# Causal masks as row-tiled matmuls, and new unit orders for the first batch, the period and the last two batches

**Trace summary.** The page is one execution under the profiler, slowest core; times in us unless marked ns, Lnnn a source line. Parts: engine busy times, 40 slices in busy tenths (PEclk is TensorE's granted clock), DMA queues, the critical chain, the costliest instruction groups (busy, mean ns, idle before and its releaser), DMA issues.

```text
span 1068.9 us, 21191 instructions
## 1 busy us (share of the span) xinstructions
PE 988.5 (92%) x8418; PEld 703.3 (66%) x8418; DVE 743.6 (70%) x1005; ACT 576.4 (54%) x792; POOL 424.6 (40%) x643
## 2 busy tenths in 40 slices
PE   3189999999999999999999999999999999999961
PEld 2067677767677677767667676767767776767631
DVE  3566776878687776868677786878677686866611
ACT  2114665555655655565665655565565555656460
POOL 4012342534443442534344352534345253544341
PEclk9569999999999999999999999999999999999995
DMA  8201324252433315242433415242432415242212
GB/s 257 78 30 61 103 69 166 65 159 101 128 118 114 132 56 185 68 151 102 124 131 97 148 55 161 93 151 102 123 121 83 163 55 170 91 133 95 72 66 79
DMA packets 83412, 119.12 MB, mean 111 GB/s; under 512 B 10864, under 2 KB 41328, under 8 KB 83312
## 3 DMA queue, kind: packets, MB, share of 16 engines
q1 hardware_dynamic: 83312, 117.73, 33.8%
HBM read 37.49 MB, written 25.69 MB: 59 GB/s over the span
## 4 chain that ended last, share of the span: by engine, by line
PE 90%; DVE 3%; issue 3%; DMA 1%; ACT 1%; POOL 1%; SPq 0%; POOLq 0%; ACTq 0%; DVEq 0%
PE bank L176 44%; PE values L450 14%; PE bank L360 11%; PE bank L418 11%; PE bank L371 8%; PE bank L228 1%; DVE row_max L381 1%; DVE low_parts L554 0%; DMA probs<-wkT 0%; ACT probs L425 0%; DMA o_reciprocals<-scratch_r 0%; DVE x_in L218 0%; PE bank L387 0%; POOL x_again L521 0%; POOL o_compact L492 0%
## 5 line engine op out<-in xcount | busy, mean ns | idle before, releaser
L381 DVE TENSOR_REDUCE row_max<-bank 128x2 f32<-128x768 f32 (+3 forms) x352 | 387.4, 1121 | 110.1 <-PE bank L371 109.9
L425 ACT ACTIVATE probs<-bank 128x1024 f32<-128x1024 f32 x320 | 321.0, 1025 | 140.6 <-PE bank L418 139.2
L432 POOL TENSOR_SCALAR_AFFINE_SELECT probs<-probs 128x256 f32<-128x256 f32 (+1 forms) x448 | 193.3, 445 | 376.1 <-ACT probs L425 374.0
L319 POOL TENSOR_TENSOR h_lo<-h,h_hi 128x512 fp32r<-128x512 f32 x96 | 128.6, 1347 | 219.2 <-ACT h_hi L316 217.4
L450 PE MATMUL values<-probs,v 128*17 128x512 f32 (+3 forms) x2048 | 173.5, 440 | 3.8 <-POOL probs L432 2.1
L360 PE MATMUL bank<-k_stack,q_stack 64*128 64x128 f32 (+3 forms) x1024 | 154.7, 369 | 7.2 <-issue 4.2
L418 PE MATMUL bank<-q_stack,k_stack 64*128 64x512 f32 (+3 forms) x1024 | 139.0, 349 | 9.9 <-DVE row_max L381 3.0
L360 PEld LDWEIGHTS bank<-k_stack,q_stack 64*128 64x128 f32 x1024 | 80.9, 188 | 80.2 <-issue 49.1
L298 ACT ACTIVATE tanh<-bank 128x512 f32<-128x512 f32 x96 | 57.5, 599 | 126.1 <-PE bank L176 126.1
L418 PEld LDWEIGHTS bank<-q_stack,k_stack 64*128 64x128 f32 x1024 | 81.3, 185 | 65.6 <-issue 23.5
L176 PE MATMUL bank<-xt_hi,wg_hi 128*128 128x256 f32 x384 | 103.6, 302 | 5.1 <-issue 5.1
(11 more groups left out here) (97 smaller groups left out, 1617.8 us busy)
## 6 DMA issues: line engine op xcount, KB each, us to landing
k_stack<-qk_hi SPq DMA_DIRECT2D x64, 256.0 KB, 3.6
q_stack<-qk_hi SPq DMA_DIRECT2D x64, 256.0 KB, 2.9
scratch_o<-o SPq DMA_DIRECT2D x64, 256.0 KB, 2.0
x_in<-x SPq DMA_DIRECT2D x16, 512.0 KB, 3.9
k_stack<-qk_lo SPq DMA_DIRECT2D x32, 256.0 KB, 4.1
q_stack<-qk_lo SPq DMA_DIRECT2D x32, 256.0 KB, 3.0
o_compact<-scratch_o SPq DMA_DIRECT2D x32, 256.0 KB
o_reciprocals<-scratch_r SPq DMA_DIRECT2D x32, 256.0 KB
```

Source lines behind the costliest of these rows:

```text
L319: signal(e.tensor_tensor(r(HT[1][:, f:f + 2, :]).rearrange("p f s -> p (f s)"), HF[:, slot, :], HT[0][:, f:f + 2, :].rearrange("p f s -> p ...
L381: signal(e.tensor_reduce(rows, scores, axis=AX.X, op=ALU.max), "d_sm")
L425: signal(e.activation(PR[:, k % 4, :, :], both(banks), ACT.Exp, scale=SCALE_S), "d_ex")
L432: last = e.affine_select(out=diag, in_=diag, compare_op=ALU.is_ge, fill=0.0, base=0, pattern=[[0, many], [1, P]], channel_multiplier=-1)
```

**Timings so far.**

| what | before |
|---|---|
| median of 3 runs | 1070.58 us (1068.76 to 1071.45) |
| the profiled execution's own time | 1070.66 us |
| its span in the profile | 1068.9 us |
| PE (TensorE matmuls) busy | 988.5 us, 92% |
| DVE busy | 743.6 us, 70% |
| ACT busy | 576.4 us, 54% |
| POOL busy | 424.6 us, 40% |
| chain that ended last, by engine | PE 90%, DVE 3%, issue 3% |
| mask matmuls on that chain | 8% of the span |

**Computes.**

```python
def reference(x, Wq, Wk, Wv, Wo, w_gate, w_up, w_down):
    xn = _layernorm(x, axis=-1)
    q, k, v = proj(xn, Wq), proj(xn, Wk), proj(xn, Wv)       # 16 heads of 16
    scores = jnp.einsum('bhsd,bhtd->bhst', q, k)
    mask = jnp.triu(jnp.ones((S, S), dtype=bool), k=1)
    scores = jnp.where(mask, -jnp.inf, scores)
    attn = jax.nn.softmax(scores / sqrt(D), axis=-1)
    s = proj_back(jnp.einsum('bhst,bhtd->bhsd', attn, v), Wo)
    gate, up = xn @ (w_gate / 127).T, xn @ (w_up / 127).T
    g = _silu((jax.nn.silu(gate) * up) @ (w_down / 127).T)
    return x + s * g
```

**Patch.** The mask of a unit becomes four matmuls of 64 rows in place of two of 128: for the even and the odd head, in their own row groups, first the upper 64 queries with all 128 keys of the diagonal tile, then the lower 64 queries with its last 64 keys. Every unit order is new. In `HEAD` the first normalisation stands ahead of the splitting of weights, and `gu 0 0` to `gu 0 2`, both `v` units and the first scores stand ahead of the branch. `PERIOD` is cut at another place of the step, so that the first four `st` of the next batch stand at its end. `TAIL` now covers the last two batches, and spreads the last batch's FFN (`gu 1 ...`, `dn 1 ...`) over that batch's own attention, down to its end; before, it ran in the step ahead. A few waits are added that the new orders need.

```diff
@@ -51,42 +51,52 @@
 
 
 HEAD = table("""
-    wt 0 0, wt 0 1, la 0 0, lb 0 0, tr 0 0 5, qk 0 0 2, qk 0 1 6, ls 0 0, ls 0 1, qk 0 2 4, ls 0 2, sm 0 0 0, mk 0 0 0,
-    sm 0 1 4, mk 0 1 4, wt 0 2, wt 0 3, wt 0 4, wt 0 5, wt 0 6, fl 0 0, fl 0 1, if 0 0, gu 0 0 0, sm 0 2 2, sm 0 3 0,
...
+    la 0 0, lb 0 0, wt 0 0, tr 0 0 4, wt 0 1, wt 0 2, wt 0 3, qk 0 0 2, wt 0 4, qk 0 1 6, la 1 0, gu 0 0 3, ld 1 0, v 0 0 2,
+    qk 0 2 1, wt 0 5, gu 0 1 5, sm 0 0 5, wt 0 6, sm 0 1 3, mk 0 0 5, mk 0 1 3, ls 0 0, sm 0 2 1, mk 0 2 1, qk 0 3 0,
+    sm 0 3 1, mk 0 3 1, fl 0 0, v 0 1 3, sm 0 4 4, mk 0 4 4, ls 0 1, sm 0 5 0, gu 0 2 2, mk 0 5 0, sm 0 6 3, fl 0 1,
+    mk 0 6 3, sm 0 7 0, mk 0 7 0, sm 0 8 5, sm 0 9 2, hs 0 0, ls 0 2, hs 0 1, ls 0 3, hs 0 2, mk 0 8 5, if 0 0, mk 0 9 2,
+    gu 0 3 0, sm 0 10 3, mk 0 10 3, gu 0 4 5, sm 0 11 3, sm 0 12 1, mt 0 0 0, mk 0 11 3, mk 0 12 1, dn 0 0 5, hs 0 3,
+    sm 0 13 2, lb 1 0, mk 0 13 2, st 0 0 0, st 0 1 0, gu 0 5 5, tr 1 0 0, hs 0 4, st 0 2 2, sm 0 14 2, mk 0 14 2, sm 0 15 4,
...
+    hs 1 5""")
 
 PERIOD = table("""
-    st 0 0 5, od -1 1, mk 0 16 3, qk 1 0 2, st 0 1 0, st 0 2 4, qk 1 1 6, sm 0 17 0, st 0 3 4, sm 0 18 2, ls 1 0, mk 0 17 0,
-    mk 0 18 2, ls 1 1, or -1 1, pv 0 0, xr -1 0, sm 0 19 4, ob -1 1, sm 0 20 0, pv 0 1, st 0 4 2, mk 0 19 4, mk 0 20 0,
...
+    st 0 4 1, ls 1 0, sm 0 18 3, mk 0 18 3, sm 0 19 5, mk 0 19 5, pv 0 1, os -1 0, st 0 5 0, qk 1 2 3, ls 1 1, sm 0 20 0,
+    od -1 1, st 0 6 5, mk 0 20 0, or -1 1, dn 0 1 2, st 0 7 5, sm 0 21 3, pv 0 2, mk 0 21 3, ld 2 0, sm 1 0 0, mk 1 0 0,
+    ob -1 1, xr -1 0, st 0 8 5, pv 0 3, sm 1 1 3, on -1 1, mk 1 1 3, gu 1 0 5, mt 0 1 0, gu 1 1 3, sm 1 2 5, st 0 9 1,
...
+    mk 1 15 0, qk 2 0 4, st 1 2 5, sm 1 16 1, mk 1 16 1, qk 2 1 0, st 1 3 3, sm 1 17 5, mk 1 17 5, pv 1 0, hs 1 5""")
 
 TAIL = table("""
-    st 0 0 5, od -1 1, mk 0 16 3, st 0 1 0, st 0 2 4, sm 0 17 0, st 0 3 4, sm 0 18 2, mk 0 17 0, mk 0 18 2, or -1 1, pv 0 0,
...
-    op -1 1 2, pv 0 9, st 0 18 3, or 0 0, ob 0 0, zr 0 0, st 0 19 1, on 0 0, pv 0 10, pv 0 11, os 0 0, od 0 1, or 0 1,
-    xr 0 0, ob 0 1, on 0 1, os 0 1, op 0 0 4, op 0 1 2""")
+    os -1 0, ls 1 0, v 1 0 1, ls 1 1, sm 0 18 3, mk 0 18 3, od -1 1, st 0 4 1, pv 0 1, sm 0 19 5, mk 0 19 5, st 0 5 2,
+    sm 0 20 0, pv 0 2, mk 0 20 0, sm 0 21 5, mk 0 21 5, dn 0 1 4, or -1 1, st 0 6 5, gu 1 0 1, sm 1 0 5, st 0 7 3, mk 1 0 5,
...
+    st 1 10 2, od 1 0, st 1 11 0, os 0 1, st 1 12 5, st 1 13 2, st 1 14 0, or 1 0, pv 1 6, op 0 0 4, st 1 15 5, st 1 16 1,
+    pv 1 7, pv 1 8, st 1 17 5, st 1 18 2, ob 1 0, st 1 19 0, pv 1 9, op 0 1 6, pv 1 10, pv 1 11, os 1 0, gu 1 4 4, xr 1 0,
+    on 1 0, od 1 1, dn 1 0 1, hs 1 3, or 1 1, gu 1 5 5, hs 1 4, hs 1 5, zr 1 0, on 1 1, ob 1 1, os 1 1, dn 1 1 1, op 1 0 0,
+    op 1 1 3""")
...
         IDF = sb("identity", [P, P])
-        IDB = sb("identity_bf16", [P, P], BF16)
-        MASK = sb("causal_mask", [P, 4, P], BF16)
+        IDB = sb("half_identities_bf16", [P, 2 * P], BF16)
+        MASK = sb("causal_mask", [P, 4, P + 64], BF16)
...
         def u_v(en, e, beta, par, k, banks, prev):
             if en == "pe":
+                after(e, "d_xl", beta, 0)
                 weights_split(e, beta, "v")
...
         def u_gu(en, e, beta, par, k, banks, prev):
             half, pair = divmod(k, FT // 2)
             if en == "pe":
+                if k == 0:
+                    after(e, "d_xl", beta, 0)
...
@@ -366,10 +379,14 @@
             i, pairs = MAXIMA[k]
             keys, n, half = P * (i + 1), len(pairs), k // (len(MAXIMA) // 2)
             if en == "pe":
-                for m in banks:
-                    scores = PS[:, m, 0:n * keys].rearrange("p (n t) -> p n t", n=n)
-                    last = nc.tensor.matmul(scores[:, :, i * P:keys], IDB[:], MASK[:, 0:n, :], start=False, stop=True,
-                                            skip_group_check=True)
+                for upper in range(2):
+                    for parity, m in enumerate(banks):
+                        low = 64 * parity
+                        scores = PS[:, m, 0:n * keys].rearrange("p (n t) -> p n t", n=n)
+                        last = nc.tensor.matmul(scores[:, :, i * P + 64 * upper:keys],
+                                                IDB[low:low + 64, low + 64 - 64 * upper:low + 192 - 64 * upper],
+                                                MASK[low:low + 64, 0:n, low:low + P - 64 * upper], start=False, stop=upper == 1,
+                                                skip_group_check=True)
                 signal(last, "f_sm")
...
             elif en == "dve":
+                after(e, "d_g", beta, k)
                 after(e, "f_op", beta, k)
...
         def later_steps(en, e, users):
             step(en, e, 0, HEAD[BRANCH + 1:], users)
-            for b in range(1, B - 1):
-                step(en, e, b, [u for u in PERIOD if b + u[1] < B], users)
-            step(en, e, B - 1, TAIL, users)
+            for b in range(1, B - 2):
+                step(en, e, b, PERIOD, users)
...
-            for m in (IDF, IDB):
-                e.affine_select(out=m[:], in_=m[:], compare_op=ALU.not_equal, fill=1.0, base=0,
-                                pattern=[[-1, P]], channel_multiplier=1).then_inc(s_const, 1)
+            for m, first, n in ((IDF, 0, P), (IDB, 64, 2 * P)):
+                e.affine_select(out=m[:], in_=m[:], compare_op=ALU.not_equal, fill=1.0, base=first,
+                                pattern=[[-1, n]], channel_multiplier=1).then_inc(s_const, 1)
             e.affine_select(out=MASK[:], in_=MASK[:], compare_op=ALU.is_ge, fill=MASKED, base=0,
-                            pattern=[[0, 4], [-1, P]], channel_multiplier=1).then_inc(s_const, 1)
+                            pattern=[[0, 4], [-1, P + 64]], channel_multiplier=1).then_inc(s_const, 1)
```

More of the change, by code:

```diff
@@ L53 @@
 HEAD = table("""
-    wt 0 0, wt 0 1, la 0 0, lb 0 0, tr 0 0 5, qk 0 0 2, qk 0 1 6, ls 0 0, ls 0 1, qk 0 2 4, ls 0 2, sm 0 0 0, mk 0 0 0,
-    sm 0 1 4, mk 0 1 4, wt 0 2, wt 0 3, wt 0 4, wt 0 5, wt 0 6, fl 0 0, fl 0 1, if 0 0, gu 0 0 0, sm 0 2 2, sm 0 3 0,
-    mk 0 2 2, ld 1 0, mk 0 3 0, gu 0 1 5, qk 0 3 3, ls 0 3, v 0 0 2, sm 0 4 0, mk 0 4 0, sm 0 5 5, mk 0 5 5, sm 0 6 0,
-    mk 0 6 0, sm 0 7 2, hs 0 0, mk 0 7 2, sm 0 8 2, la 1 0, mk 0 8 2, gu 0 2 0, sm 0 9 5, hs 0 1, hs 0 2, mk 0 9 5,
-    sm 0 10 0, mk 0 10 0, lb 1 0, sm 0 11 5, sm 0 12 0, mk 0 11 5, mk 0 12 0, dn 0 0 2, gu 0 3 3, mt 0 0 0, gu 0 4 5, hs 0 3,
@@ L59 @@
[L59 to L68, removed]
@@ L69 @@
-    sm 1 15 0, mk 1 15 0, sm 1 16 3, os 0 0, hs 1 5""")
-PERIOD = table("""
-    st 0 0 5, od -1 1, mk 0 16 3, qk 1 0 2, st 0 1 0, st 0 2 4, qk 1 1 6, sm 0 17 0, st 0 3 4, sm 0 18 2, ls 1 0, mk 0 17 0,
-    mk 0 18 2, ls 1 1, or -1 1, pv 0 0, xr -1 0, sm 0 19 4, ob -1 1, sm 0 20 0, pv 0 1, st 0 4 2, mk 0 19 4, mk 0 20 0,
[L74 to L81, removed]
@@ L83 @@
-TAIL = table("""
-    st 0 0 5, od -1 1, mk 0 16 3, st 0 1 0, st 0 2 4, sm 0 17 0, st 0 3 4, sm 0 18 2, mk 0 17 0, mk 0 18 2, or -1 1, pv 0 0,
-    xr -1 0, sm 0 19 4, ob -1 1, sm 0 20 0, pv 0 1, st 0 4 2, mk 0 19 4, mk 0 20 0, dn 0 1 6, st 0 5 2, st 0 6 0, st 0 7 5,
-    sm 0 21 2, mk 0 21 2, pv 0 2, on -1 1, st 0 8 2, pv 0 3, mt 0 1 6, os -1 1, st 0 9 4, pv 0 4, st 0 10 5, op -1 0 4,
-    st 0 11 0, st 0 12 2, pv 0 5, od 0 0, st 0 13 5, pv 0 6, st 0 14 0, st 0 15 4, pv 0 7, st 0 16 3, pv 0 8, st 0 17 3,
-    op -1 1 2, pv 0 9, st 0 18 3, or 0 0, ob 0 0, zr 0 0, st 0 19 1, on 0 0, pv 0 10, pv 0 11, os 0 0, od 0 1, or 0 1,
-    xr 0 0, ob 0 1, on 0 1, os 0 1, op 0 0 4, op 0 1 2""")
+    la 0 0, lb 0 0, wt 0 0, tr 0 0 4, wt 0 1, wt 0 2, wt 0 3, qk 0 0 2, wt 0 4, qk 0 1 6, la 1 0, gu 0 0 3, ld 1 0, v 0 0 2,
@@ new lines @@
+    mk 0 15 4, ld 2 0, qk 1 0 0, hs 0 5, sm 0 16 2, mk 0 16 2, gu 1 0 5, qk 1 1 4, st 0 3 2, sm 0 17 0, pv 0 0, mk 0 17 0,
+    ls 1 0, sm 0 18 4, ls 1 1, sm 0 19 2, mk 0 18 4, mk 0 19 2, qk 1 2 6, sm 0 20 0, st 0 4 4, pv 0 1, mk 0 20 0, st 0 5 4,
+    qk 1 3 3, sm 0 21 4, mk 0 21 4, st 0 6 1, dn 0 1 6, mt 0 1 2, pv 0 2, st 0 7 0, st 0 8 4, la 2 0, sm 1 0 2, ls 1 2,
+    pv 0 3, mk 1 0 2, st 0 9 0, gu 1 1 5, sm 1 1 0, st 0 10 2, mk 1 1 0, pv 0 4, sm 1 2 3, mk 1 2 3, v 1 0 2, sm 1 3 3,
+    mk 1 3 3, sm 1 4 0, hs 1 0, pv 0 5, mk 1 4 0, sm 1 5 5, mk 1 5 5, od 0 0, st 0 11 2, gu 1 2 0, st 0 12 2, sm 1 6 5,
@@ new lines @@
+    mk 1 6 5, sm 1 7 2, mk 1 7 2, hs 1 1, st 0 13 0, lb 2 0, hs 1 2, sm 1 8 5, st 0 14 0, mk 1 8 5, pv 0 6, sm 1 9 2, pv 0 7,
+    mk 1 9 2, ls 1 3, or 0 0, st 0 15 0, sm 1 10 5, mk 1 10 5, st 0 16 0, pv 0 8, dn 1 0 3, gu 1 3 0, sm 1 11 4, st 0 17 2,
+    mk 1 11 4, v 1 1 6, sm 1 12 0, mk 1 12 0, sm 1 13 3, st 0 18 5, mk 1 13 3, hs 1 3, mt 1 0 1, gu 1 4 5, gu 1 5 0,
+    st 0 19 3, sm 1 14 5, pv 0 9, on 0 0, mk 1 14 5, tr 2 0 0, ob 0 0, st 1 0 4, pv 0 10, st 1 1 2, pv 0 11, sm 1 15 0,
+    mk 1 15 0, st 1 2 4, qk 2 0 6, sm 1 16 1, mk 1 16 1, hs 1 4, qk 2 1 3, pv 1 0, st 1 3 5, sm 1 17 0, zr 0 0, mk 1 17 0,
@@ new lines @@
+    hs 1 5""")
+PERIOD = table("""
```

(32 more changed lines are left out.)

**Effect.** The kernel now needs 4.8% less time.

The kernel after takes 1019.99 us (median, 1018.91 to 1020.29), before it took 1070.21 us in the runs beside it: a ratio of 0.952, 95% interval 0.950 to 0.955, so 50 us less. The forecast was 1030 us with a range of 1008 to 1052.

A forecast was written before the change was run, and what follows sets the result against it. The prediction took TensorE alone to bound the middle, with idle time at both ends. From 1070.6 us it took 14 for masks, 15 for the head and 12 for the tail, giving about 1030 us, range 1008 to 1052.

The forecast's parts named there:

- Masks: At 352 mask units: four 64-row matmuls take 0.18 us a unit in place of 0.22, saving 14 us.
- The step that failed there: In the mask units: the change from 64-row to 128-row work falls away, part of the estimated 0.18 us a unit.
- DVE has room over a stretch: In a stretch of the middle: DVE is busy 45.84 of 61.50 us, so only cheaper TensorE work shows there.
- Tail: At the end: one batch's FFN, 144 matmuls or 17 us, moves from full stretches into gaps, saving 12 us.
- chain of reciprocals: At the tail: the chain of reciprocals, normalisation and the last projection stays; no separate size given.
- Head: At the start: three FFN units, v and first scores run before the branch, taking back 15 of 52 us lost.
- The strongest rival: In the mask units: four 98 ns loads don't overlap, a unit takes 392 ns, kernel about 1104 us; slower given 0.07.

**Why the prediction was right, and where its terms were off.**

The main cause: TensorE was full in the steady steps and idle at both ends, and the change acts on all three. Cut at the same batches' transposes, 22.0 of the 50 us come from twelve steps of 58.80 us in place of 60.63, 17.2 us from the end and 11.1 us from the start. The new orders with the old masks have the same gains at the ends, 17.4 and 10.8 us, but steps of 61.64 us; so the ends come from the orders, and the steps from the masks and the new period together. The forecast had the three places and the direction right (14, 12 and 15 us, 41 in sum); the sizes of all three were off, two of them too small and one too large.

- **Masks, forecast 14 us, from 0.04 us a unit, came to 22.0 us in the steps.** The reasoning was that four small matmuls are cheaper than two large ones and that the change from 64-row to 128-row work falls away. The first half is nearly nothing for a mask of one pair: where no change follows, it takes 0.10 us in either form. (Only the two widest masks of a step gain in themselves: 0.25 us in place of 0.54 between 64-row neighbours, some of which is the change of rows.) The 0.22 us that the forecast took for a mask was that of one ahead of the values, with a change of the weights' columns from 128 to 17 in it. What is won is the change of rows: a pair of 384-column scores ahead of its mask takes 0.24 us in the mean of a step in place of 0.34. The Trainium skill, "TensorEngine Tiling (Array Packing)", Key Properties, says that changing the tiling mode drains TensorE; the trace agrees, with about 0.1 us for one change.
- **The step that failed there: the change of rows does not fall away by itself.** With weights of 128 rows and 128 columns behind the mask it only moves from ahead of the mask to behind it, and in the old order that is so for nine of 17 groups of masks. The row-tiled masks in the old orders took 1061.4 us, 10 us less than before, but their steps of 60.45 us give only 2 of these; most of the rest lies ahead of the 4th batch's transposes, and its cause stays open. The new orders with the old masks made the step longer, since they put masks between 64-row scores. Together they give 58.80 us. Taking the row-tiled masks out of the full change costs 35 us, 34 of them in the steps; putting them into the old kernel gives 10. The forecast gave the period's order no share at all; the mask and the order around it have to be costed as one thing. That its 14 us came out near the right size was partly luck.
- **What else the old order cost.** It has TensorE wait for DVE and ACT for some tenths of a microsecond at a time, which a page of the profile does not count as idle where a matmul's duration reaches into the next: by an estimate from the traces some 0.7 us a step before, 1.3 us with row-tiled masks in the old order, 0.2 us after the full change. A score pair and the st (transposed scores) behind it stood 0.53 us apart before, and 0.74 us with the faster masks. Moving that st by one place made the step 0.8 us longer, as three st in a row then waited for ACT's exp. That DVE has room over a stretch, as the forecast had it, says nothing on the single wait. The Trainium skill, "TensorEngine Tiling (Array Packing)", PSUM Bottleneck, says that tiling speeds up TensorE but not the evacuation of PSUM, which may become the limit; these waits, of up to 1.04 us for ACT to free its banks, agree.
- **Tail, forecast 12 us, came to 17.2 us.** The mechanism was right: FFN matmuls out of full stretches into gaps. Moved back ahead, the last 80 of its 144 matmuls cost 14.1 us, of which some 9.4 us are their own time, an estimate at 0.117 us each. Under-sized was that they lie in the one long gap: TensorE waited 18.1 us ahead of the last projection, and 1.1 us now. Behind the gap the clock also counted: the last projection's matmuls started 0.21 us apart at a granted clock of 0.50 in the gap (the lower level, 1.2 GHz), and 0.12 us apart when dn, the second FFN product, ran just ahead of them. The last dn then bears it, its first matmuls 0.21 us apart behind a wait of 4.8 us; by this trace that cost nothing, as the projection still waited 1.1 us for its operand. The old tail's chain of reciprocals, which the forecast held fixed, did stay: from the last values to the end the kernel after takes about 25 us, the kernel before 28.
- **Head, forecast 15 us, came to 11.1 us, and with only the head new the kernel took 5.9 us less.** The wait for the reductions of low parts (12.8 us) went, as forecast, and the stop at the branch shrank from 5.1 to 3.7 us. What the forecast did not name: with the first normalisation ahead of the splitting of weights, the first transposes start at 9.4 us in place of 14.6. At the second batch's transposes the lead was 17.0 us, more than the 15 forecast, although the early FFN units hold banks that the first scores need (a wait of 10.3 us for DVE's h). The next step then took 65.2 us in place of 59.2 and gave 6 us back; in it TensorE waited several times for ACT's exps, up to 2.1 us at once. With the head alone 163 more matmuls were done by 100 us, and the fourth batch's transposes came only 4.9 us earlier. The forecast costed the products and not the banks and exps that the early units bring forward. The granted clock over the first 100 us also rose, from 0.80 to 0.90; its share was not separated.
- **The strongest rival, mask loads that don't overlap (1104 us), did not occur:** four loads and their matmuls passed in 0.10 us.

What stays open: how the 1.65 us by which a step of the old order with row-tiled masks is longer than one of the full change divide. By the estimate above about 1.1 us are waits and 0.2 us two more changes of rows; no kernel took these waits all away in the old order.

**What to carry to other kernels.**

A matmul that switches TensorE between 64 and 128 rows costs about 0.1 us each way here, and so does going over from 128-column weights to the values' 17 columns, so count the changes along the whole order, with what stands behind the piece as well as ahead of it, before sizing a re-tiled piece; without the right neighbours most of the gain is only moved. Work that depends on nothing late is best kept for the one long gap at the end, where it also keeps the clock up for what follows (here the last projection's matmuls, 0.12 us apart in place of 0.21). An engine that a page of the profile calls full can still hold short waits: look at distances between starts.

**What was not expected of the hardware.**

Four bf16 matmuls of 64 rows (128 and 64 columns in each of two row groups), with their four weight loads, took 0.10 us between 64-row neighbours, as long as two of 128 rows and 128 columns with 128-column weights of 128 rows behind them (0.09 us in the kernel before). With the same number of rows but the values' 17-column weights behind them, the same two matmuls took 0.22 us, as if the rows had changed. The half clock after a gap cost the last projection 2 us: its 24 matmuls took about 5.0 us behind the 18.1 us gap, and 3.1 us behind dn, whose own first matmuls were slow in their place.
